# K's per-head transpose moved from TensorE and ScalarE to VectorE and DMA, and its products moved up to two groups later

## The chip, the cores and the metric

One Trainium2 chip, one core of it. The metric is the device time of one execution in microseconds, the median of several runs. The profile is one execution on the same core.

## What is computed

A linear-attention block and a feed-forward block over 2048 tokens of width 512, in float32:

```python
xn = _layernorm(x)                      # x: (1, 2048, 512)
q = elu(heads(xn @ Wqk + bqk)); k = q   # 16 heads of 32
v = silu(xn @ Wv + bv);  u = silu(xn @ Wu + bu)
kv  = einsum('bhnd,bhne->bhde', k, heads(v))   # a 32x32 matrix per head, summed over all tokens
out = einsum('bhnd,bhde->bhne', q, kv)
s = (u * _layernorm(out, ln_g, ln_b)) @ Wo + bo
g = silu(ffn(xn))                       # silu(xn @ Wg.T) * (xn @ Wup.T), then @ Wdown.T, hidden width 2048
x + s * g
```

K and Q are the same array, since both use Wqk. `kv` sums over tokens, so a matmul for it needs K with tokens on the partitions, while the projections leave K with its features on the partitions. That is why K is transposed at all.

## The kernel before

**Tiles.** The 2048 tokens are four tiles of 512 (`NT = 4`, `t` or `i`), worked on in two passes `p` of two tiles. A pass computes twenty *groups* of 256 output features of the hidden arrays: K0, K0+1 (K, which is also Q), U0, U0+1 (u), and then gate(p,c) and up(p,c) for eight pieces `c` of the feed-forward block. A group covers both tiles of the pass and is done by Strassen's scheme: seven products instead of eight, each of two k-steps, and each k-step is three matmuls (`product`: hi by hi, hi by lo, lo by hi, which makes float32 accuracy out of rounded operands). So a product is 6 matmuls and a group is 42. PSUM banks 0 to 3 (BA, BB, BD, BC) take the products; banks 4 to 7 take everything else: v, the down projection, kv, and before the change K's transposes.

**How a group hangs together.** `run_group` waits by product. The fifth product adds onto BA and needs `p1_done`, ScalarE's `snapshot` of BA. The sixth needs `u3_done` (VectorE's two `u_sums`). The seventh adds onto BC and needs `c22_done`, with which VectorE has drained BC. The blocks C22, C21, C12 are drained by VectorE (`u_blocks`, `gate_blocks`, `up_blocks`), C11 by ScalarE or VectorE. U's blocks go to `hb` (U0) and `g` (U0+1), get their silu there, and are stored to `u_dram` by `store_u(p, 0)` and `store_u(p, 1)`. The gate's blocks go to `g` as well, so the C22 of gate(p,0) waits for the landing of `store_u(p, 1)` (`u_stored[1]`).

**Weights.** In pass 0 each group's weights are loaded raw (`load_raw`), summed and rounded by GpSimd and ScalarE into the ring `wop_hi`/`wop_lo` of two slots, and stored for pass 1 (`store_ops`, eight DMAs, 1.84 MB in all). `weight_his` of a group on ScalarE reuses the slot of two groups before and so waits for all eight stores of that group (`ops_stored`). On ScalarE `weight_his(gate(p,1))` stands ahead of `snapshot(up(p,0))`. In pass 1 the operands are loaded back (`load_ops`, 1.84 MB a group) as soon as their slot is free.

**Queues.** Every DMA is issued by SyncE, in program order, into one hardware queue over 16 DMA engines. The order in `block.sync` is written out by hand; a wait in it holds back every later DMA.

**K's way to kv before.** K of tile `t` lies in `half_of(rb, t % 2)`. `transpose_k(t)` on TensorE makes 16 transposes of 128x128 into banks 4 to 7, `k_nats(t)` on ScalarE copies the four banks to SBUF (`knat_home(t)`: a half of `ra` for tiles 0 and 1, of `f` for tiles 2 and 3). `accumulate_kv(t)` makes 64 small matmuls (32x32; the trace records 128 for a tile) into bank 4 or 5, and `kv_add(t)` on VectorE adds the bank to `kvblk`. TensorE's order in a pass is: U0, transpose_k(2p), U0+1, accumulate_kv(2p), transpose_k(2p+1), gate(p,0), accumulate_kv(2p+1), up(p,0), gate(p,1), the down projection, up(p,1) and so on.

## Time and profile before

| | us |
|---|---|
| median of 3 runs | 692.27 (691.77 to 693.53) |
| profiled execution, whole time | 692.08 |
| profiled execution, span from first to last instruction | 690.3 |
| TensorE busy in the span | 680.4 (99%) |
| VectorE busy | 489.8 (71%) |
| ScalarE busy | 277.6 (40%) |
| GpSimd busy | 333.5 (48%) |
| DMA, share of 16 engines | 67.7% |

Times in the trace are counted from the start of the span. Pass 0's U groups lie at 54 to 75 us, pass 1's at 362 to 383 us. DMA is not evenly loaded: its share is near 1 from 58 to 94 us and from 372 to 392 us, and lower in most other places. The median and the profiled execution differ by 0.19 us.

### The profile page before, as it was taken

Reading aid. Unit: us, or ns where it says so; the run is one execution under the profiler, and the core shown is the slowest. Engines: PE = TensorE matmul, PEld = TensorE weight load, DVE = VectorE, ACT = ScalarE, POOL = GpSimd, SP = SyncE. Lnnn points to the kernel's source line nnn. Section 1 sums busy time; section 2 is a strip of 40 time slices with the busy share of each in tenths; the row PEclk is TensorE's granted clock in tenths of the full one; section 3 lists DMA queues with packets and bytes.
Section 4 is the critical chain, followed back from the end, with each engine's and each line's share of the span. In section 5 each row is a group of like instructions: output and inputs, shape, how many; then the busy total and the mean of one; then the engine's idle time right before and its main releaser. Section 6 shows DMA issues by size and latency. Waiting matters only on the chain.

```text
span 690.3 us, 10369 instructions
## 1 busy us (share of the span) xinstructions
PE 680.4 (99%) x3624; PEld 563.6 (82%) x3624; DVE 489.8 (71%) x751; ACT 277.6 (40%) x477; POOL 333.5 (48%) x310
## 2 busy tenths in 40 slices
PE   8999999999999999999999999999999999999997
PEld 7778788888887788888888878888888888888886
DVE  6795365667579568778554366878797788969884
ACT  4578744345243434345455422225042313341340
POOL 4568679696778959782000004224050404134542
PEclk9999999999999999999999999999999999999999
DMA  6159987997848667460688865649595965724683
GB/s 233 57 208 349 355 290 259 310 397 268 306 134 295 233 227 270 176 221 33 214 305 290 295 231 161 232 149 359 155 318 174 373 213 177 259 78 147 250 315 143
DMA packets 99027, 163.25 MB, mean 236 GB/s; under 512 B 9888, under 2 KB 47008, under 8 KB 96160
## 3 DMA queue, kind: packets, MB, share of 16 engines
q1 hardware_dynamic: 98976, 162.58, 67.7%
q8 instruction: 30, 0.49, 0.3%
q14 instruction: 21, 0.17, 0.1%
HBM read 94.12 MB, written 68.43 MB: 235 GB/s over the span
## 4 chain that ended last, share of the span: by engine, by line
PE 89%; DVE 8%; issue 2%; DMA 1%; ACT 1%; SPq 0%; POOL 0%; DVEq 0%; ACTq 0%; POOLq 0%
PE bank L1637 28%; PE bank L1639 28%; PE bank L1638 28%; PE bank L1841 2%; PE bank L1850 1%; PE bank L1771 1%; PE bank L1760 1%; DMA raw<-in_w_v 1%; DVE stats L1176 1%; DVE f L1508 1%; DVE hb L1351 1%; DVE hb L1410 1%; DVE xt_lo L1276 1%; DVE ra L1228 0%; DVE xt_lo L1531 0%
## 5 line engine op out<-in xcount | busy, mean ns | idle before, releaser
L1637 PE MATMUL bank<-xt_hi,wop_hi 128*128 128x512 f32 x352 | 138.0, 392 | 1.3 <-DVE u L1334 1.1
L1639 PE MATMUL bank<-xt_hi,wop_lo 128*128 128x512 f32 x352 | 137.0, 389 | 0.0
L1638 PE MATMUL bank<-xt_lo,wop_hi 128*128 128x512 f32 x352 | 137.0, 389 | 0.0
L1637 PE MATMUL bank<-xb_hi,wop_hi 128*128 128x512 f32 x272 | 106.6, 392 | 0.0
L1639 PE MATMUL bank<-xb_hi,wop_lo 128*128 128x512 f32 x272 | 105.9, 389 | 0.0
L1638 PE MATMUL bank<-xb_lo,wop_hi 128*128 128x512 f32 x272 | 105.9, 389 | 0.0
L741 POOL TENSOR_TENSOR hb<-hb 128x512 f32<-128x512 f32 x7 | 11.3, 1615 | 179.5 <-DVE hb L1433 179.5
L1063 ACT ACTIVATE h_hi<-hb 128x512 fp32r<-128x512 f32 x57 | 34.3, 631 | 126.1 <-DVE hb L1410 125.2
L1637 PEld LDWEIGHTS bank<-xt_hi,wop_hi 128*128 128x128 f32 x352 | 66.1, 188 | 16.3 <-DVE u L1334 2.3
L1637 PE MATMUL bank<-h_hi,wd 128*128 128x512 f32 x200 | 78.2, 391 | 0.1
L1638 PE MATMUL bank<-h_lo,wd 128*128 128x512 f32 x200 | 77.8, 389 | 0.0
L1639 PE MATMUL bank<-h_hi,wd 128*128 128x512 f32 x200 | 77.8, 389 | 0.0
L1639 PEld LDWEIGHTS bank<-xt_hi,wop_lo 128*128 128x128 f32 x352 | 66.1, 188 | 13.8
L1638 PEld LDWEIGHTS bank<-xt_lo,wop_hi 128*128 128x128 f32 x352 | 66.1, 188 | 13.3
L1351 DVE TENSOR_TENSOR g<-bank,u 128x512 f32<-128x512 f32 x54 | 36.9, 688 | 38.4 <-PE bank L1639 37.0
L1508 DVE TENSOR_TENSOR f<-f,bank 128x512 f32<-128x512 f32 x64 | 43.7, 684 | 28.1 <-PE bank L1639 28.0
L1490 DVE TENSOR_TENSOR f<-f,bank 128x512 f32<-128x512 f32 x90 | 58.6, 684 | 4.5
L1637 PEld LDWEIGHTS bank<-xb_hi,wop_hi 128*128 128x128 f32 x272 | 51.1, 188 | 11.0 <-DVE g L1351 0.5
L1639 PEld LDWEIGHTS bank<-xb_hi,wop_lo 128*128 128x128 f32 x272 | 51.0, 188 | 10.7
L1638 PEld LDWEIGHTS bank<-xb_lo,wop_hi 128*128 128x128 f32 x272 | 51.1, 188 | 10.3
L1329 DVE TENSOR_TENSOR u<-bank,u 128x512 f32<-128x512 f32 x40 | 27.5, 686 | 44.3 <-PE bank L1639 36.8
L695 POOL TENSOR_TENSOR wop_lo<-wsum,wop_hi 128x512 fp32r<-128x512 f32 x40 | 53.7, 1364 | 0.0
(158 smaller groups left out, 1265.6 us busy)
## 6 DMA issues: line engine op xcount, KB each, us to landing
ops_dram<-wop_hi SPq DMA_DIRECT2D x60, 256.0 KB, 4.5
ops_dram<-wop_lo SPq DMA_DIRECT2D x60, 256.0 KB, 4.5
wop_hi<-ops_dram SPq DMA_DIRECT2D x60, 256.0 KB, 3.4
wop_lo<-ops_dram SPq DMA_DIRECT2D x60, 256.0 KB, 4.4
raw<-in_w_in SPq DMA_DIRECT2D x20, 512.0 KB, 4.1
wd<-seven_dram SPq DMA_DIRECT2D x7, 896.0 KB, 6.1
raw_down<-in_w_down SPq DMA_DIRECT2D x8, 512.0 KB, 5.5
q_dram<-rb SPq DMA_DIRECT2D x4, 1024.0 KB, 6.6
```

Of the source, the lines that this page charges most:

```text
L695: pool.tensor_tensor(wop(wop_lo, gamma, op, ops), src, f32(wop(wop_hi, gamma, op, ops)), ALU.subtract)\
L741: pool.tensor_tensor(h_sum(T3), b22, b12, ALU.subtract).then_inc(ht_sum, 1)
L1063: act.activation(h_hi[:, i, :], hb[:, i, :], ACT.Copy).then_inc(h_rounded, 1)
L1176: dve.bn_stats(stats[:, n % 2, b, :], source).then_inc(ln_stats, 1)
L1329: dve.tensor_tensor(u2[:, :], bank[BB][:, :], u2[:, :], ALU.add).then_inc(u2_done, 1)
L1351: return dve.tensor_tensor(dst, bank[psum][:, :], u[:, :], ALU.add)
L1490: dve.tensor_tensor(dst, dst, bank[4 + b][:, :], ALU.add).then_inc(f_added, 1)
L1508: dve.tensor_tensor(f[:, n, :], f[:, n, :], source, ALU.add).then_inc(f_added, 1)
L1637: pe.matmul(out, w[0], a[0], start=first, stop=False, skip_group_check=onto)
L1638: pe.matmul(out, w[0], a[1], start=False, stop=False, skip_group_check=onto)
L1639: return pe.matmul(out, w[1], a[0], start=False, stop=last, skip_group_check=onto)
L1841: last = pe.matmul(bank[4 + b][:, m * P:(m + 1) * P], half_of(ra, 0)[:, m, b * P:(b + 1) * P], kvblk[:, m, :], start=True, stop=True)
```

## The change

Each tile's K is transposed by VectorE in 32x32 blocks (`dve.transpose`, 128x512 at a time, four for a tile), which turns each block but leaves it on its own group of 32 partitions. One DMA of 1 MB stores the tile to the new scratch array `turn_dram`, and four DMAs of 256 KB, each to 32 partitions, load it back with the blocks on the partitions where they belong. TensorE's 64 transposes and ScalarE's 16 copies go. The scratch round trip is 4.2 MB stored and 4.2 MB loaded in all, half of it in each pass.

```diff
+            def turn_store(n, region, stored):
+                sp.dma_start(turn_dram[n].rearrange("g p x -> p g x"), region).then_inc(stored, 16)
+
+            def turn_load(n, region, loaded):
+                for g_ in range(P // DH):
+                    own = slice(g_ * DH, (g_ + 1) * DH)
+                    sp.dma_start(region[own, :, :], turn_dram[n][g_].rearrange("(g p) x -> p g x", p=DH)).then_inc(loaded, 16)
+
+            def turn_store_k(t):
+                sp.wait_ge(k_turned, NK * (t + 1))
+                turn_store(t, knat_home(t), k_turn_stored[t])
+
+            def turn_load_k(t):
+                sp.wait_ge(k_turn_stored[t], 16)
+                turn_load(t, knat_home(t), k_turn_loaded[t])
...
                 store_u(p, 1)
+                turn_store_k(2 * p)
+                turn_store_k(2 * p + 1)
                 if p == 0:
                     next_weights(gate(0, 1))
+                    turn_load_k(0)
...
                         next_weights(up(0, c + 1))
+                        if c == 0:
+                            turn_load_k(1)
...
                         next_weights(gate(1, c + 1))
+                        if c == 0:
+                            turn_load_k(2)
+                            turn_load_k(NT - 1)
...
-                k_nats(2 * p)
...
-                k_nats(2 * p + 1)
...
                 c22(gamma, home[:, BLOCK_22, :])
+                k_turn(2 * p + j, range(0, 1))
                 c21(gamma, home[:, BLOCK_21, :])
+                k_turn(2 * p + j, range(1, 2))
                 c12(gamma, home[:, BLOCK_12, :])
+                k_turn(2 * p + j, range(2, NK))
+
+            def k_turn(t, which):
+                dve.wait_ge(k_done, 8 * (t // 2 + 1))
+                if t >= 2:
+                    dve.wait_ge(g_stored, 32)
+                for m in which:
+                    dve.transpose(knat_home(t)[:, :, m * P:(m + 1) * P].rearrange("p g (b n) -> p g b n", b=NB),
+                                  half_of(rb, t % 2)[:, m, :].rearrange("p (b g n) -> p g b n", b=NB, n=DH)).then_inc(k_turned, 1)
...
                 one_product(gamma, 5, BD, A22, 5, False)
+                if at_sixth:
+                    at_sixth()
                 pe.wait_ge(c22_done, gamma + 1)
                 one_product(gamma, 6, BC, S4, 6, False)
...
-                transpose_k(2 * p)
                 run_group(group(p, U0 + 1))
-                accumulate_kv(2 * p)
-                transpose_k(2 * p + 1)
                 run_group(gate(p, 0))
-                accumulate_kv(2 * p + 1)
-                run_group(up(p, 0))
+                run_group(up(p, 0), at_sixth=lambda: accumulate_kv(2 * p))
...
-                    run_group(gate(p, c))
+                    run_group(gate(p, c), at_sixth=(lambda: accumulate_kv(2 * p + 1)) if c == 1 else None)
```

`kv_add(2p)` moves on VectorE to behind the blocks of up(p,0), and `kv_add(2p+1)` to behind C22 of gate(p,1). In pass 1 the first load of Q and of u for the attention stage moves later on SyncE to fit. The rest of the schedule stands.

SyncE in pass 0, from the last store of U0+1's weights on. `u_dram<-g` is `store_u(0, 1)`, `raw<-in_w_in` loads the weights of gate(0,1), and the `ops_dram` rows behind it store those of gate(0,0). Before:

```order
52 L418 DMA ops_dram<-wop_hi 128x256 [waits w_split]
53 L418 DMA ops_dram<-wop_lo 128x256
54 L508 DMA u_dram<-g 128x2x512 [waits c11_done,u_done]
55 L508 DMA u_dram<-g 128x2x512
56 L491 DMA raw<-in_w_in 128x1024 [waits w_split]
57 L418 DMA ops_dram<-wop_hi 128x512 [waits w_split]
```

After:

```order
54 L507 DMA u_dram<-g 128x2x512 [waits c11_done,u_done]
55 L507 DMA u_dram<-g 128x2x512
56 L511 DMA turn_dram<-ra 128x4x512 [waits k_turned] x2
57 L490 DMA raw<-in_w_in 128x1024 [waits w_split]
58 L417 DMA ops_dram<-wop_hi 128x512 [waits w_split]
59 L417 DMA ops_dram<-wop_lo 128x512
60 L417 DMA ops_dram<-wop_hi 128x512 [waits w_split]
61 L417 DMA ops_dram<-wop_lo 128x512
62 L417 DMA ops_dram<-wop_hi 128x512 [waits w_split]
63 L417 DMA ops_dram<-wop_lo 128x512
```

Two stores of 1 MB each now stand between u's stores and gate(0,0)'s weight stores.

SyncE at the same place in pass 1, where `wop_hi<-ops_dram` loads weights; the four `prod_done` waits belong to gate(1,1). After (before, the rows of `turn_dram` are not there, and the load of Q follows at once):

```order
323 L507 DMA u_dram<-g 128x2x512
324 L511 DMA turn_dram<-f 128x4x512 [waits k_turned] x2
325 L433 DMA wop_hi<-ops_dram 128x512 [waits prod_done]
326 L433 DMA wop_lo<-ops_dram 128x512
327 L433 DMA wop_hi<-ops_dram 128x512 [waits prod_done]
328 L433 DMA wop_lo<-ops_dram 128x512
329 L433 DMA wop_hi<-ops_dram 128x256 [waits prod_done]
330 L433 DMA wop_lo<-ops_dram 128x256
331 L433 DMA wop_hi<-ops_dram 128x512 [waits prod_done]
332 L433 DMA wop_lo<-ops_dram 128x512
333 L516 DMA f<-turn_dram 32x4x512 [waits k_turn_stored2]
334 L516 DMA f<-turn_dram 32x4x512 x3
```

The weights of gate(1,1) and both stores now stand ahead of the load of tile 2's turned K.

TensorE in pass 0, at the first `accumulate_kv`. Before, between U0+1 and gate(0,0):

```order
283 L1639 MATMUL bank<-xb_hi,wop_lo 128x512
284 L1771 MATMUL bank<-f,ra 32x32 [waits v_done,knat_done]
285 L1771 MATMUL bank<-f,ra 32x32 x63
286 L1760 MATMUL bank<-ident,rb 128x128 [waits knat_done,k_done]
287 L1760 MATMUL bank<-ident,rb 128x128 x11
```

After, ahead of the seventh product of up(0,0):

```order
359 L1661 MATMUL bank<-xt_hi,wop_lo 128x512
360 L1783 MATMUL bank<-f,ra 32x32 [waits v_biased,v_done,k_turn_loaded0]
361 L1783 MATMUL bank<-f,ra 32x32 x63
362 L1659 MATMUL bank<-xb_hi,wop_hi 128x512 [waits w_split,c22_done]
363 L1660 MATMUL bank<-xb_lo,wop_hi 128x512
```

The transposes are gone, the kv products moved by almost two groups, and they wait for a DMA instead of ScalarE's copies.

## Rows read from the trace of the kernel before

**Rows 1.** Page, part 1: busy us, share of the span, instructions of TensorE.
```profile
PE 680.4 (99%) x3624; PEld 563.6 (82%) x3624; DVE 489.8 (71%) x751; ACT 277.6 (40%) x477; POOL 333.5 (48%) x310
```

**Rows 2.** TensorE's longest wait for another engine: us in total, times, longest us.
```profile
PE bank L1644 <- POOL ident L772: 1.6, 1, 1.6
```

**Rows 3.** Timeline of TensorE, pass 0: start us, length, line, shape, count.
```profile
63.51 1.91 PE L1760 MATMUL bank<-ident,rb 128*128 128x128 f32 x16
65.17 0.48 PE L1637 MATMUL bank<-xb_hi,wop_hi 128*128 128x512 f32 x1
...
77.01 2.03 PE L1760 MATMUL bank<-ident,rb 128*128 128x128 f32 x16
78.79 0.48 PE L1637 MATMUL bank<-xb_hi,wop_hi 128*128 128x512 f32 x1
```

**Rows 4.** Timeline of TensorE, pass 1, the same columns.
```profile
371.89 1.91 PE L1760 MATMUL bank<-ident,rb 128*128 128x128 f32 x16
373.56 0.48 PE L1637 MATMUL bank<-xb_hi,wop_hi 128*128 128x512 f32 x1
...
382.95 0.39 PE L1639 MATMUL bank<-xb_hi,wop_lo 128*128 128x512 f32 x1
...
385.04 1.53 PE L1760 MATMUL bank<-ident,rb 128*128 128x128 f32 x12
...
387.19 0.48 PE L1637 MATMUL bank<-xb_hi,wop_hi 128*128 128x512 f32 x1
```

**Rows 5.** Stretches: busy us of each engine, granted clock, DMA share, GB/s.
```profile
76.00:90.00 14.00, 13.30 (x207) 11.13 (x204) 4.72 (x10) 9.45 (x19) 10.93 (x12) 1.00 0.98 332
374.00:392.00 18.00, 17.80 (x207) 14.82 (x206) 5.65 (x11) 7.48 (x14) 0.00 (x0) 1.00 1.00 361
...
84.00:86.00 2.00, 2.00 (x11) 1.65 (x10) 0.69 (x1) 0.61 (x2) 2.00 (x3) 1.00 1.05 404
```

**Rows 6.** Timeline of SyncE's DMA issues, pass 0.
```profile
74.89 0.92 SPq L418 DMA_DIRECT2D ops_dram<-wop_lo  x1
76.47 0.88 SPq L508 DMA_DIRECT2D u_dram<-g  x2
...
84.78 0.44 SPq L418 DMA_DIRECT2D ops_dram<-wop_lo  x1
```

**Rows 7.** DMA issues: count, KB, us to landing; around 77.4, then 84.8 us.
```profile
u_dram<-g SPq DMA_DIRECT2D x1, 512.0 KB, 5.2
...
ops_dram<-wop_lo SPq DMA_DIRECT2D x1, 128.0 KB, 4.3
```

**Rows 8.** Timeline of ScalarE, pass 0: weight_his of gate(0,1), snapshot of up(0,0).
```profile
89.91 0.62 ACT L852 ACTIVATE wop_hi<-raw 128x512 fp32r<-128x512 f32 x1
90.78 0.63 ACT L855 ACTIVATE wop_hi<-wsum 128x512 fp32r<-128x512 f32 x1 [0.26 <-POOL wsum L684]
91.68 0.63 ACT L861 ACTIVATE wop_hi<-wsum 128x512 fp32r<-128x512 f32 x1 [0.27 <-POOL wsum L686]
...
92.53 0.58 ACT L929 ACTIVATE u<-bank 128x512 f32<-128x512 f32 x1
```

**Rows 9.** Timeline of VectorE, pass 1: C21 of U0, C22 of gate(1,0).
```profile
370.73 0.69 DVE L1351 TENSOR_TENSOR hb<-bank,u 128x512 f32<-128x512 f32 x1 [1.96 <-PE bank L1639]
...
393.56 0.69 DVE L1351 TENSOR_TENSOR g<-bank,u 128x512 f32<-128x512 f32 x1 [1.23 <-DMA u_dram<-g]
```

**Rows 10.** DMA issues around 386.7 us: the second store of u.
```profile
u_dram<-g SPq DMA_DIRECT2D x1, 512.0 KB, 7.0
```

**Rows 11.** Groups by shape of VectorE: count, busy us, mean ns.
```profile
L1487 DVE COPY f<-bank 128x512 f32<-128x512 f32 x8 | 5.1, 684 | 0.0
...
L1531 DVE TENSOR_TENSOR xt_lo<-ra,xt_hi 128x512 fp32r<-128x512 f32 x4 | 4.7, 1228 | 0.0
```

**Rows 12.** Timeline of TensorE at the start: the same matmul, early and later.
```profile
1.55 3.91 PE L1644 MATMUL bank<-ident 128*128 128x128 f32 x20 [1.55 <-POOL ident L772]
...
7.58 1.50 PE L1644 MATMUL bank<-ident 128*128 128x128 f32 x12
```

More of the change, by code:

```diff
@@ L60, in build @@
         q_dram = scratch("q_dram", (NT, P, NK, TILE))
+        turn_dram = scratch("turn_dram", (2 * NT, P // DH, P, TILE))
         u_dram = scratch("u_dram", (NT, P, NK, TILE))
@@ L177, in build @@
         k_done = sem("k_done")
-        knat_ready = sem("knat_ready")
-        knat_done = sem("knat_done")
+        k_turned = sem("k_turned")
+        k_turn_stored = [sem(f"k_turn_stored{t}") for t in range(NT)]
+        k_turn_loaded = [sem(f"k_turn_loaded{t}") for t in range(NT)]
         kv_ready = sem("kv_ready")
@@ L600, in _ @@
                             sp.dma_start(half_of(ra, j), xT[:, :, (2 + j) * TILE:(3 + j) * TILE]).then_inc(xt_ready[j], 16)
-                    if p == 1 and c == 0:
-                        sp.wait_ge(kv_added, 1 + NT)
-                        for j in range(2):
-                            sp.wait_ge(q_stored[j], 32)
-                            sp.wait_ge(u_stored[j], 64)
-                        sp.dma_start(half_of(ra, 0), q_dram[0]).then_inc(q_loaded, 16)
                     s = c // 2
@@ L627, in _ @@
                         load_ops(up(p, c + 1))
+                    if p == 1 and c == 0:
+                        sp.wait_ge(kv_added, NT)
+                        for j in range(2):
+                            sp.wait_ge(q_stored[j], 32)
+                            sp.wait_ge(u_stored[j], 64)
+                        sp.dma_start(half_of(ra, 0), q_dram[0]).then_inc(q_loaded, 16)
                     if p == 1 and c % 2 == 0 and 2 <= c <= 6:
@@ L1032, in u_silus @@
                 in_place(BLOCK_12, c12_done)
-            def k_nats(t):
-                if t == 0:
-                    act.wait_ge(x_split, 2 * NB)
-                    act.wait_ge(t_split, 4)
-                if t == 2:
-                    act.wait_ge(g_stored, 32)
-                for b in range(NB):
-                    act.wait_ge(knat_ready, NB * t + b + 1)
-                    act.activation(knat_home(t)[:, b, :], bank[nat_bank(t, b)][:, :], ACT.Copy).then_inc(knat_done, 1)
             def gate_silus(gamma):
@@ L1567, in _ @@
                 u_blocks(p, 1)
-                kv_add(2 * p)
                 u_sums(gate(p, 0))
                 gate_blocks(gate(p, 0))
-                kv_add(2 * p + 1)
                 u_sums(up(p, 0))
                 up_blocks(NCP * p, up(p, 0))
+                kv_add(2 * p)
                 for c in range(1, NCP):
@@ L1582, in _ @@
                     else:
-                        gate_blocks(gate(p, c))
+                        gate_blocks(gate(p, c), (lambda: kv_add(2 * p + 1)) if c == 1 else None)
                     if by_seven(C - 1):
@@ L1753, in transpose_k @@
                     pe.wait_ge(f_added, sums(NCP, 0))
-                else:
-                    pe.wait_ge(knat_done, NB * t)
-                for b in range(NB):
-                    if t % 2 == 1 and nat_bank(t, b) == kv_bank(t - 1):
-                        pe.wait_ge(kv_added, t + 1)
-                    for m in range(NK):
-                        last = pe.transpose(bank[nat_bank(t, b)][:, m * P:(m + 1) * P],
-                                            half_of(rb, t % 2)[:, m, b * P:(b + 1) * P], ident[:, :])
-                    last.then_inc(knat_ready, 1)
-            def accumulate_kv(t):
-                pe.wait_ge(knat_done, NB * (t + 1))
-                pe.wait_ge(v_done, NB * (t + 1))
                 for m in range(NK):
```

12 lines of the change are left out of this document (6 added, 6 removed).

## Prediction

> **What bounds the kernel now.** I read the page first: TensorE is busy in 99% of the span [rows 1], and its longest wait for another engine is 1.6 us, at the very start [rows 2]. So its instruction stream is the time, and whatever leaves the stream is gained, as long as nothing makes it wait. Then the timeline around K's transposes [rows 3, 4], and then the DMA: its 16 engines are full from 76 to 90 us (share 0.98) and from 374 to 392 us (share 1.00) [rows 5]. These are the two places where the change adds traffic. So the second question is who waits for a landing there: ScalarE and VectorE do, closely [rows 6 to 10].
>
> **What is removed.** 64 transposes. By start to start they take 65.17 - 63.51 = 1.66 and 78.79 - 77.01 = 1.78 us in pass 0 [rows 3], 373.56 - 371.89 = 1.67 and 387.19 - 385.04 = 2.15 us in pass 1 [rows 4]. Sum 7.3 us. All of it is on the path, since TensorE waits for nothing. ScalarE's 16 copies go too; they hid behind TensorE and give nothing. The kv products only move: same count, same cost.
>
> **What is added on VectorE.** Sixteen transposes of 128x512, none in this trace. The nearest rows are a copy of that shape, 0.68 us, and the slowest two-input operation of it, 1.23 us [rows 11]. One stands ahead of C21, where VectorE has 1.96 us idle [rows 9]; the others follow where nobody waits within 2 us. Either value hides; I take 0.68 and a cost of nothing. The transposes of U0+1 end near 75 us, ahead of the moment when SyncE reaches them.
>
> **What is added on DMA, pass 0.** I keep the time axis of before. One product is 6 matmuls; a group of 42 takes from 373.56 to 382.95 plus a last step, so 9.5 us and 1.36 us a product [rows 4]. After the change U0+1 starts at 63.5, gate(0,0) at 73.0 us. The landing that gates it does not come sooner: u's second store was issued at 76.9 and landed 5.2 us later, at 82.1 [rows 6, 7]. SyncE was still issuing until 75.8 (74.89 + 0.92) and was free for only 0.6 us before this store [rows 6], so it can come at most 0.6 us earlier, and likely less with a full queue.
>
> First stall: gate(0,0)'s C22 needs that landing, and the seventh product needs C22. TensorE is there at 73.0 + 6 x 1.36 = 81.2; C22 is out at 82.3 to 82.9 (82.1 less 0 to 0.6, plus 0.1, plus 0.69). About **1.4 us**.
>
> Second stall, the large one. The two turned stores, 2.1 MB, are queued ahead of gate(0,0)'s weight stores. At the 361 GB/s of a full stretch [rows 5] they take 5.8 us. The last weight store landed at 84.78 + 4.3 = 89.1 us [rows 6, 7]; now 5.8 later, less 0.6 for the earlier issue and 0.3 for the little idle time that was there: 94.0. ScalarE's `weight_his(gate(0,1))` waits for it, and could start at 89.9 before [rows 8], so 0.8 us of slack was all there was. Behind it in ScalarE's order stands `snapshot(up(0,0))`. From the start of the one to the end of the other it took 93.11 - 89.91 = 3.2 us, 0.5 of it waits for GpSimd that will be over [rows 8], so 2.7: `p1_done` at 96.7. TensorE wants it at the fifth product of up(0,0): 82.6 + 1.36 + 4 x 1.36 = 89.4. It stands for **7.2 us**. Tile 0's load, 1.05 MB behind the weight stores (2.9 us), lands at 96.9 and the seventh product is reached at 99.4, so that one is covered; it costs if the loads run at half the rate or less.
>
> **What is added on DMA, pass 1.** gate(1,0) starts at 371.9 + 9.5 = 381.4 and its seventh product is reached at 389.6. Its C22 started at 393.56 in the trace, released by u's second store [rows 9], which landed 7.0 us after its issue near 386.5 [rows 10], behind a queue full since 372. Earlier requests do not empty a full queue sooner. So C22 is out at 394.3: **4.7 us**. Before, TensorE came to this product at 395.5 and never saw that wait. The removal only lays it bare.
>
> The queue behind u's store now holds 2.1 MB of turned stores, gate(1,1)'s weights of 1.84 MB and tile 2's load of 1.05 MB: 5.8 + 5.1 + 2.9 = 13.8 us at 361 GB/s, after 393.5: landed at 407.3. TensorE reaches the seventh product of up(1,0) at 394.3 + 1.36 + 6 x 1.36 = 403.9, where the kv products of tile 2 need it: **3.4 us**. Tile 3's load has a whole group more and is covered. At 404 GB/s, the best of these stretches [rows 5], it would be 1.9 us.
>
> **The last wait.** `kv_add(2p+1)` (four operations of 0.3 us and the hops) must be through before the down projection takes the bank, and only one product (1.36 us) covers it: 0.15 us in each pass, **0.3**.
>
> **Sum.** 692.1 - 7.3 + 1.4 + 7.2 + 4.7 + 3.4 + 0.3 = **701.8 us**, made against the profiled execution, 0.2 us under the median of before. The gain is on the path and real; the waits that it uncovers and lengthens are more than twice as large.
>
> **Rivals.**
>
> *The stores pass beside the rest.* If the queue has room that the share of 0.98 hides, the turned stores delay nothing. Then the second stall starts from 88.5 instead of 94.0 and is 1.7 us, and tile 2's load lands at 401.5, in time: 692.1 - 7.3 + 1.4 + 1.7 + 4.7 + 0.3 = 692.9, no change. If u's stores also land earlier by as much as TensorE is ahead (1.7 us), the first and third stall shrink to 0.8 and 3.0: 690.6. To be clearly faster, gate(0,0)'s stores must land before 90 us and u's second store in pass 1 before 392. Against it: 7.0 us from issue to landing [rows 10]. Chance 0.1.
>
> *Loads to 32 partitions run at half the rate.* No row shows such a load; the rows bound it only from above. At half of 361 GB/s tile 2's load takes 5.8 us instead of 2.9, and the fourth stall is 6.3: 704.7. In pass 0 tile 0's load would land at 99.8 against 99.4, nearly covered. Chance 0.2. The Trainium skill says so: SBUF — State Buffer, Door 1 (the DMA port swizzle), gives partitions 0 to 31 only 8 of the 16 ports and 189 GB/s at 1 MiB against 328 for all 128 partitions. Nothing above rests on it.
>
> *TensorE slows after a stall.* Its granted clock is 1.00, that is 2.4 GHz, in every stretch read here [rows 5], but it never stood longer than 1.6 us. At the start, after standing, 20 small matmuls took 3.91 us (0.20 each), and later 12 took 1.50 (0.13) [rows 12]. If 3 us behind the long stall run at half speed, that costs 1.5 us: 703.3; behind two stalls 3.0: 704.8. Chance 0.2. The Trainium skill, TensorE: Matmul & The Clock Gate, rules for kernel authors, warns of idle gaps that put the clock back to its half level; by that rule the long stall would do it.
>
> *VectorE's transposes are slow.* Above about 1.9 us each, C21 of the U groups comes late and each group pays the excess; at 2.5 us some 2 us over the four: 704. Chance 0.05.
>
> **How the numbers follow.** The forecast has 0.45. Its own range is 698.5 (404 GB/s, less the full 0.6 us at the first stall) to 703. The range of 8 in 10 goes from 696, half-way to the first rival, to 707, slow loads and one slow clock together. Bound for no change is 0.3% of 692.3, about what a measurement can tell: 690.2 to 694.3. The first rival falls into it or below, so faster 0.04, same 0.08; the rest is slower, 0.88.
>
> **What would show it.** In the changed trace: ScalarE's `weight_his(gate(0,1))` starts near 94 us, released by `ops_dram<-wop`; TensorE idle about 7 us ahead of the fifth product of up(0,0), put down to ScalarE's `u`; C22 of gate(1,0) at 393 to 394 released by `u_dram<-g`; a stand ahead of tile 2's kv products behind `turn_dram`. Wrong would be: a landing of gate(0,0)'s stores under 90 us, no idle of TensorE above 2 us, or transposes over 1.9 us.

## The result and the profile after

| | before | after |
|---|---|---|
| median us (runs) | 692.75 (4) | 710.46 (4) |
| lowest to highest | 691.77 to 693.53 | 709.01 to 712.94 |
| profiled execution, its span | 692.1, 690.3 | 709.07, 707.3 |
| mean granted clock | 1.00 | 0.985 |

The ratio is 1.0257, 95% interval 1.0237 to 1.0277: slower by 2.6%, 17.7 us. The forecast was 701.8 us and the range ended at 707. Slower was right, the size was not: 9.7 us forecast from the profiled execution, 17.0 measured there.

The page, part 1, as in [rows 1]. 64 transposes have left TensorE, and its busy time has nevertheless risen by 1.3 us: matmuls that stayed have become longer.

```profile
PE 681.7 (96%) x3560; PEld 562.5 (80%) x3560; DVE 501.1 (71%) x767; ACT 269.1 (38%) x461; POOL 334.4 (47%) x310
```

TensorE's waits (us in total, times, longest); before, the longest for another engine was 1.6 us [rows 2].

```profile
PE bank L1659 <- ACT u L953: 6.6, 1, 6.6
PE bank L1659 <- DVE g L1363: 5.8, 2, 4.7
PE bank L1783 <- issue: 3.6, 2, 2.5
PE bank L1783 <- DMA f<-turn_dram: 2.4, 1, 2.4
```

The timeline of TensorE at these places. In brackets stands the idle time ahead and what ended it. A *stall* here is idle time that another engine or a DMA ended, a *hole* is idle time that the profile puts down to `issue`, with nothing that TensorE waited for.

```profile
82.53 0.50 PE L1659 MATMUL bank<-xb_hi,wop_hi 128*128 128x512 f32 x1 [1.06 <-DVE g L1363]
...
96.19 0.79 PE L1659 MATMUL bank<-xb_hi,wop_hi 128*128 128x512 f32 x1 [6.56 <-ACT u L953]
96.78 0.63 PE L1660 MATMUL bank<-xb_lo,wop_hi 128*128 128x512 f32 x1
...
99.55 0.39 PE L1661 MATMUL bank<-xt_hi,wop_lo 128*128 128x512 f32 x1
...
115.31 0.25 PE L1783 MATMUL bank<-f,ra 128*32 128x32 f32 x2 [2.46 <-issue]
...
116.66 0.63 PE L1660 MATMUL bank<-xb_lo,wop_hi 128*128 128x512 f32 x1
...
404.13 0.79 PE L1659 MATMUL bank<-xb_hi,wop_hi 128*128 128x512 f32 x1 [4.70 <-DVE g L1363]
404.72 0.63 PE L1660 MATMUL bank<-xb_lo,wop_hi 128*128 128x512 f32 x1
...
410.35 0.39 PE L1659 MATMUL bank<-xt_hi,wop_hi 128*128 128x512 f32 x1
...
419.07 1.36 PE L1783 MATMUL bank<-ra,f 128*32 128x32 f32 x128 [2.40 <-DMA f<-turn_dram]
420.37 0.80 PE L1659 MATMUL bank<-xb_hi,wop_hi 128*128 128x512 f32 x1
420.96 0.63 PE L1660 MATMUL bank<-xb_lo,wop_hi 128*128 128x512 f32 x1
```

All four stalls of the forecast are there. Behind the three longer ones, and behind a hole of 2.46 us that nobody forecast, a matmul takes 0.63 us and the next starts 0.43 later, where 0.39 and 0.23 are usual. The stretches say why: the granted clock (the number ahead of DMA share and GB/s) falls towards 0.5, the 1.2 GHz level, and comes back to 1.00.

```profile
90.00:95.00 5.00, 0.00 (x0) 0.00 (x0) 0.00 (x0) 1.32 (x3) 2.40 (x4) 0.75 1.04 307
95.00:100.00 5.00, 3.81 (x10) 3.04 (x11) 3.57 (x5) 1.74 (x5) 5.00 (x6) 0.57 1.04 315
...
115.00:120.00 5.00, 4.69 (x15) 3.73 (x16) 2.52 (x6) 2.15 (x4) 4.73 (x7) 0.66 1.04 413
...
405.00:410.00 5.00, 5.00 (x13) 3.84 (x13) 0.69 (x1) 1.72 (x4) 0.00 (x0) 0.51 1.06 403
410.00:415.00 5.00, 5.00 (x24) 4.08 (x23) 2.19 (x4) 0.25 (x1) 0.00 (x0) 1.00 1.08 241
415.00:420.00 5.00, 2.60 (x116) 1.99 (x117) 3.67 (x6) 1.80 (x3) 0.00 (x0) 1.00 1.08 275
420.00:425.00 5.00, 5.00 (x57) 4.03 (x45) 1.53 (x3) 0.12 (x1) 0.00 (x0) 0.66 1.01 257
```

What the clock costs, by counting: from 404.13 to 410.35 there are 15 matmuls in 6.22 us; at the usual pace they take 0.34 + 14 x 0.227 = 3.52, so 2.70 are lost. The same count gives 1.43 behind 96.19, 1.61 from 116.29 and 1.46 from 420.37: 7.2 us.

The ledger on the profiled executions: 7.3 less for the transposes; stalls 1.06 + 6.56 + 4.70 + 2.40 = 14.7; the clock 7.2; the holes put down to issue in the kv products, 2.46 and 1.14 for 0.69 and 1.06 before, 1.8. Sum +16.4 of 17.0 us.

The timeline of ScalarE ahead of the second stall, the counterpart of [rows 8]:

```profile
93.68 0.63 ACT L876 ACTIVATE wop_hi<-raw 128x512 fp32r<-128x512 f32 x1 [8.10 <-DMA ops_dram<-wop_lo]
95.56 0.57 ACT L953 ACTIVATE u<-bank 128x512 f32<-128x512 f32 x1
```

And that of VectorE: one of the 16 transposes, and C22 of gate(0,0) and of gate(1,0), released by u's second store, as in [rows 9]:

```profile
61.93 0.69 DVE L1402 STREAM_TRANSPOSE ra<-rb 128x512 f32<-128x512 f32 x1
81.78 1.29 DVE L1363 TENSOR_TENSOR g<-bank,u 128x512 f32<-128x512 f32 x2 [3.60 <-DMA u_dram<-g]
...
403.38 1.29 DVE L1363 TENSOR_TENSOR g<-bank,u 128x512 f32<-128x512 f32 x2 [7.23 <-DMA u_dram<-g]
```

SyncE, the counterpart of [rows 6]. Tile 2's and tile 3's loads stand behind gate(1,1)'s weights, whose last pair is issued only when product 7 of gate(1,0) lets it, at 407.

```profile
76.47 2.38 SPq L511 DMA_DIRECT2D turn_dram<-ra  x2
...
89.33 0.70 SPq L417 DMA_DIRECT2D ops_dram<-wop_lo  x1
...
407.45 0.43 SPq L433 DMA_DIRECT2D wop_lo<-ops_dram  x1
407.93 3.76 SPq L516 DMA_DIRECT2D f<-turn_dram  x8
```

### The profile page after: what moved, and what is told of

The parts are those of the page before. It is cut to its first block, busy times and chain, and to the rows that moved or that the text cites. A ratio compares the mean times of both kernels' runs of the same rounds, so it can differ in the third digit from the quotient of the medians.

```text
span 707.3 us, 10261 instructions
## 1 busy us (share of the span) xinstructions
PE 681.7 (96%) x3560; PEld 562.5 (80%) x3560; DVE 501.1 (71%) x767; ACT 269.1 (38%) x461; POOL 334.4 (47%) x310
## 4 chain that ended last, share of the span: by engine, by line
PE 77%; DVE 5%; DMA 3%; issue 1%; SPq 1%; ACT 0%; POOL 0%; DVEq 0%; ACTq 0%
PE bank L1659 25%; PE bank L1661 24%; PE bank L1660 24%; PE bank L1853 2%; DMA f<-turn_dram 1%; DMA u_dram<-g 1%; PE bank L1862 1%; PE bank L1783 1%; SPq L417 1%; DVE f L1531 1%; DMA ops_dram<-wop_lo 1%; DVE ra L1240 0%; DVE xt_lo L1554 0%; DVE ra L1243 0%; DVE rb L1211 0%
## 5 line engine op out<-in xcount | busy, mean ns | idle before, releaser
L1659 PE MATMUL bank<-xb_hi,wop_hi 128*128 128x512 f32 x272 | 109.4, 402 | 12.3 <-ACT u L953 6.6
L1661 PE MATMUL bank<-xb_hi,wop_lo 128*128 128x512 f32 x272 | 108.1, 397 | 0.0
L1660 PE MATMUL bank<-xb_lo,wop_hi 128*128 128x512 f32 x272 | 108.0, 397 | 0.0
```

The lines of the kernel that those rows point to most:

```text
L1659: pe.matmul(out, w[0], a[0], start=first, stop=False, skip_group_check=onto)
L1660: pe.matmul(out, w[0], a[1], start=False, stop=False, skip_group_check=onto)
L1661: return pe.matmul(out, w[1], a[0], start=False, stop=last, skip_group_check=onto)
```

## The experiments

Ratios are against runs of the kernel before on the same chip, with a 95% interval in brackets. Where two versions are compared, their profiled executions are compared place by place, and the medians over all; stalls in pass 0 differ by 1 to 3 us between executions of the same code there, so single profiles are read for what waits for what, and medians for sizes.

**1. The removal alone.** The kernel before without the transposes and ScalarE's copies, then also with pass 1's second u blocks in a buffer of their own (`raw`). Both leave out the turning of K: the kv products read K as it lies, in as many and as large matmuls.

```diff
-                transpose_k(2 * p)
-                k_nats(2 * p)
-                transpose_k(2 * p + 1)
-                k_nats(2 * p + 1)
```
```diff
-                home = (hb, g)[j]
+                home = (hb, raw if p else g)[j]
```

> The kernel before without the 64 transposes and 16 copies, kv products in their old places from K as it lies (so kv is wrong), and no turned DMAs at all. It is what the removal alone can give. Theory 'u's second store lays a wait bare': TensorE comes to the seventh product of gate(1,0) at 391.5 and C22 comes out at 394.3, a stand of 2.8 us, and about 687.6 us in all. Rival 'the removal is gained whole': 684.8 us, no stand in gate(1,0).

> The kernel before without K's 64 transposes and ScalarE's copies (the kv products take K unturned, so kv and y are wrong), and with the blocks of U0+1 in pass 1 in a buffer of their own, so that C22 of gate(1,0) does not wait for u's second store. Without that second edit the removal left a wait of 3.46 us at 393.4 and 1.2 us of lower clock, and measured 690.95 in its profile instead of 684.8. Theory (the removal's missing gain is this wait, the clock behind it and two holes of instruction supply of 1.45 and 0.70 us in the kv products): now 4.7 us less, 686 to 687 us, with the holes left. Rival (the queue, full there, only moves the wait to the next landing, gate(1,1)'s weight stores): 689 to 691 us.

Without transposes: 692.16 us, ratio 0.9977 (0.9960 to 0.9993), profiled 690.95, a gain of 1.1 us (profiled executions) to 1.6 us (ratio) for 7.3 removed. The wait for u's second store stands bare:

```profile
393.40 0.80 PE L1635 MATMUL bank<-xb_hi,wop_hi 128*128 128x512 f32 x1 [3.46 <-DVE g L1349]
```

With the buffer: 687.76 us, ratio 0.9920 (0.9889 to 0.9951), profiled 685.06. The forecast's arithmetic, 692.1 - 7.3 = 684.8, comes out in that execution, granted clock 1.00. It is the fastest of six, which go up to 690.34; by the ratio the gain is 5.5 us, and the interval, 3.4 to 7.7 us, holds the 7.3. By the ratios the second edit is worth 0.57%, 3.9 us. So the 7.3 us are real where nothing makes TensorE wait, and more than half of them were not to be had without that second edit. The removal needs a slack that the kernel did not have.

**2. The clock.** Filler matmuls into a free bank where TensorE stands; first too many (44 and 30), then fitted (28 and 18).

```diff
+                if gamma == up(0, 0):
+                    pe.wait_ge(v_biased, 2 * NB)
+                    keep_warm(28)
                 pe.wait_ge(p1_done, gamma + 1)
...
+                if gamma == gate(1, 0):
+                    pe.wait_ge(f_added, sums(NCP, 0))
+                    keep_warm(18)
                 pe.wait_ge(c22_done, gamma + 1)
```

> The changed kernel with small matmuls of the identity into an unused bank in the two longest stands: 44 ahead of the fifth product of up(0,0), 30 ahead of the seventh of gate(1,0). Theory 'the clock falls behind a long stand': the granted clock stays 1.00 behind these two, where it was 0.57 and 0.51, and the matmuls behind them take 0.39 instead of 0.63 us; that is worth 1.5 + 2.8 = 4.3 us, so about 705 us; the two falls behind the kv products stay. Rival 'the slow matmuls come from something else (the full DMA queue, the switch of operands)': 709 or slower, with matmuls of 0.63 us in the same places.

> The changed kernel with filler matmuls into a bank that is free, in the two long stalls only: 28 ahead of the fifth product of up(0,0) and 18 ahead of the seventh of gate(1,0), at 0.23 us each 6.4 and 4.1 us against stalls of 6.56 and 4.70, so that they end where the stall ends. They start where the stall starts. It computes the same. Theory (TensorE's lower clock behind these two stalls costs about 1.5 and 2.8 us): the products behind them run at 0.39 and 0.48 us from the first, the mean granted clock rises from 0.985 to about 0.995, and the time falls by 4 us against the changed kernel, to 705 to 706.5 us. Rival (the slow matmuls are slow for another reason, such as their operands' supply next to the DMA): durations there stay 0.63 and 0.79 us and the time stays at 709 to 710 us.

Filler records are two to a matmul. 44 and 30: 708.5 us (1.0218, 1.0199 to 1.0236); the fillers ran 3.3 and 1.7 us past the moment at which TensorE could have gone on. Fitted: 708.13 (1.0212, 1.0175 to 1.0249), some 2 to 3 us under the changed kernel, where 4 were expected; that interval overlaps the changed kernel's 1.0237 to 1.0277, so the time alone does not prove the gain. The matmuls behind both stalls run at full speed:

```profile
399.60 4.18 PE L1666 MATMUL bank<-ident 128*128 128x128 f32 x36
404.99 0.50 PE L1659 MATMUL bank<-xb_hi,wop_hi 128*128 128x512 f32 x1 [1.21 <-DVE g L1363]
405.33 0.39 PE L1660 MATMUL bank<-xb_lo,wop_hi 128*128 128x512 f32 x1
...
420.90 1.93 PE L1789 MATMUL bank<-ra,f 128*32 128x32 f32 x128 [6.09 <-DMA f<-turn_dram]
```

The last row tells where the rest went: TensorE comes to tile 2's product at 414.8 instead of 416.7 and stands there 6.09 us, not 2.40. That load lands when it lands, at 419 to 421 us in both. So it is TensorE's standing, and not the DMA beside it, that slows the matmuls behind these two stalls: with the DMA share still at 1.03 and 1.05 they run at full speed once fillers bridge the stall. How long a stall has to be is not shown; experiment 4 has one of 3.04 us that the clock outlives.

**3. The bytes.** Same DMAs, 32 of 512 columns each, in the stores and in the loads. The other 15/16 of K are not moved, and kv is computed from what lies there.

```diff
-turn_dram[n].rearrange("g p x -> p g x"), region)
+turn_dram[n].rearrange("g p x -> p g x")[:, :, 0:32], region[:, :, 0:32])
```

> The changed kernel, but each turned store and load moves 32 of 512 columns (1/16 of the bytes, the same number of DMAs), so kv is computed from K that is mostly not moved. Theory 'added bytes in a full queue': gate(0,0)'s weight stores land near 89 us again instead of 93.6, the stand ahead of the fifth product of up(0,0) falls from 6.6 us to about 2, the stand ahead of tile 2's kv products is gone, those behind u's second store (1.1 and 4.7 us) stay, and with fewer long stands the lower clock costs at most 3 us: about 695 us. Rival 'TensorE simply comes too early for the waits of the stores of before, the bytes matter little': 705 or more, with the 6.6 us stand in place.

700.0 us (1.0088, 1.0067 to 1.0110), between the 695 expected and the rival's 705: 10 us of the 17.7 hang on the bytes. The wait for ScalarE falls from 6.56 to 1.94 us and the one for the turned load is gone. The one for u's second store in pass 1 is 5.58: that landing does not depend on the turned traffic behind it. As long as the removal is kept, the price of this wait, 5.6 us and the lower clock behind it, stays.

**4. The order of the stores in pass 0.** The turned stores behind gate(0,0)'s weight stores.

```diff
+                if p == 0:
+                    next_weights(gate(0, 1))
                 turn_store_k(2 * p)
                 turn_store_k(2 * p + 1)
                 if p == 0:
-                    next_weights(gate(0, 1))
                     turn_load_k(0)
```

> The changed kernel with pass 0's two turned stores put behind the load of gate(0,1)'s weights and gate(0,0)'s weight stores. Theory 'ScalarE's snapshot waits behind the weight stores' landing': weight_his(gate(0,1)) starts near 89 us, the stand ahead of the fifth product of up(0,0) falls to about 2 us and keeps the clock, but tile 0's load now lands near 97 to 98 us, and the seventh product waits for it from about 94: a stand of 3 to 4 us there. Sum about 4 us better than the changed kernel with the clock, 705 us. Rival 'the order of these DMAs does not matter because the bytes are the same': 709 us, the sum of both stands again above 7 us and the lower clock behind one.

711.47 us (1.0247, 1.0221 to 1.0273), no gain; the rival held. The wait for ScalarE is 3.04 us, and a new one ahead of tile 0's product takes its place. Here the order only chose who waits.

```profile
93.87 0.50 PE L1660 MATMUL bank<-xb_hi,wop_hi 128*128 128x512 f32 x1 [3.04 <-ACT u L954]
...
101.27 1.93 PE L1784 MATMUL bank<-f,ra 128*32 128x32 f32 x128 [4.29 <-DMA ra<-turn_dram]
```

The first of these two stalls left the clock alone: the matmuls from 93.87 us on take 0.50 and 0.40 us, and the granted clock from 94 to 98 us is 1.00. In the changed kernel a stall of 2.40 us was followed by the lower clock. The hole of 2.47 us at 118.07 in this execution left the clock at 1.00 too, while one of 2.46 us in the changed kernel did not. So the length of a stall does not by itself tell whether the clock falls.

**5. The wait for u's store in pass 1**, taken out of the changed kernel by the same edit as in experiment 1.

> The changed kernel, but in pass 1 the blocks of U0+1 and with them the source of u's second store lie in a buffer of their own, so C22 of gate(1,0) does not wait for u_dram<-g to land. It computes the same. Theory (this wait alone costs 4.70 us of stall at 404.13 and some 2.8 us of lower clock behind it, 404 to 410): the stall is gone, the matmuls there stay at 0.39 and 0.48 us instead of 0.63 and 0.79, and the time falls by 7.5 us against the changed kernel, less what the later stand at tile 2's turned load (2.40 us) grows by, since TensorE now comes there earlier. SyncE issues that load as soon as the last product of gate(1,0) is through, 4.7 us or more earlier as well, so that stand keeps its size: about 702 to 703 us. Rival (the full queue sets when that load lands): the stand grows by about 4.7 us and takes the gain back: 707 to 709 us.

711.64 us (1.0252, 1.0213 to 1.0291): nothing. The stall of 4.70 us is gone and TensorE comes to tile 2's product 7.3 us sooner, for this:

```profile
421.28 1.94 PE L1783 MATMUL bank<-ra,f 128*32 128x32 f32 x128 [11.92 <-DMA f<-turn_dram]
```

The rival holds, and more: the load lands at 421, 2 us later than in the changed kernel. SyncE came to it at 407.19 against 407.93; it spent the time between on issuing into a full queue (2.47 us for the two turned stores, then single issues of 2.12 and 1.99 us where 0.43 is usual). So pass 1's real limit is this landing. The wait for u's store lay in its shadow: taken out alone, it bought nothing.

**6. The rate of that load.** In the changed kernel the DMA share is 1.08 from 410 to 420 us, but only 241 to 275 GB/s move. The loads write 32 partitions each. First each load writes 128 partitions of other data, in another order than the kv products want:

```diff
-                    sp.dma_start(region[own, :, :], turn_dram[n][g_].rearrange("(g p) x -> p g x", p=DH))
+                    sp.dma_start(region[:, g_, :], turn_dram[n][g_])
```

> The changed kernel, but each of the four turned loads of a tile writes all 128 partitions of one quarter of the buffer, the same bytes in as many DMAs, instead of 32 partitions of the whole of it. What arrives is not in the order that the kv products want, so kv and y are wrong; nothing else differs. Theory A (DMAs that write 32 partitions run slower; the stretch 410 to 420 us of the changed kernel moved 241 to 275 GB/s at a DMA share of 1.08, against about 400 elsewhere): the rate there is about 400, tile 2's load lands at least 2 us earlier, the stand of 2.40 us ahead of the kv products and the lower clock behind it (1.5 us) are gone: 706 to 707 us. Theory B (the queue is simply full): the rate and the landing stay, within 0.5 us, and the time stays at 709 to 711 us.

704.28 us (1.0159, 1.0123 to 1.0194), 6.2 under the changed kernel. The same stretch:

```profile
410.00:415.00 5.00, 5.00 (x23) 4.14 (x22) 1.71 (x3) 0.60 (x1) 0.00 (x0) 0.99 1.03 383
415.00:420.00 5.00, 5.00 (x145) 4.04 (x145) 4.15 (x7) 1.80 (x3) 0.00 (x0) 1.00 1.04 381
```

The wait for the load and the clock behind it are gone (2.40 + 1.46 us). The other 2.3 us of the medians' difference are not placed; in pass 0 the stretch from 105 to 110 moves 401 GB/s, not 294. So the prediction's rival of slow loads is shown in kind. The Trainium skill, SBUF — State Buffer, Door 1 (the DMA port swizzle), expects it, 189 GB/s against 328; here it is some 260 against 380 in stretches with other transfers among them, so less than a factor of two.

Then the right data, 128 partitions wide: the source is now a slice of four blocks of 32 rows.

```diff
-                    sp.dma_start(region[own, :, :], turn_dram[n][g_].rearrange("(g p) x -> p g x", p=DH))
+                    sp.dma_start(region[:, g_, :], turn_dram[n][:, own, :])
```

> The changed kernel, but each of a tile's four turned loads brings one quarter of the tokens for all 128 partitions instead of all tokens for 32 partitions: the same bytes in the same number of DMAs, in packets of 2 KB. It computes the same. Theory (DMAs that write 32 partitions run at 240 to 280 GB/s with the 16 DMA engines full, wide ones at 380 to 400): 6 us less than the changed kernel, as with the wide loads of other data, so 704 to 705 us; no wait for f<-turn_dram; 380 GB/s and more in 410 to 420 us. Rival (the 6 us came from something else in that run): 709 to 711 us.

> The changed kernel with both edits in pass 1: the blocks of U0+1 in a buffer of their own, and the turned loads 128 partitions wide. It computes the same. Alone, the first gave nothing (the 4.7 us that C22 no longer waited came back as 11.9 instead of 2.4 us ahead of tile 2's kv product, with the lower clock behind), the second 6 us. Theory (the loads' rate sets that landing): SyncE reaches the loads at 407 as before, the load lands at about 413 to 414 instead of 421, TensorE is there at 409.4, stands 4 us instead of 5.3 + 0 and loses about 1.5 us to the clock: 2 to 3 us less than with wide loads alone, 701 to 703 us. Rival (what is queued ahead sets the landing): the stand is 7 us or more, and the time stays at 704 to 706 us.

724.33 us (1.0444, 1.0422 to 1.0466), 14 us more; with u's buffer 724.03, the same. Theory and rival were both wrong, for a third reason. While these loads run alone, the DMA share is a quarter:

```profile
110.00:115.00 5.00, 5.00 (x14) 3.93 (x14) 1.98 (x3) 0.26 (x1) 0.00 (x0) 0.60 0.26 101
...
425.00:430.00 5.00, 0.11 (x1) 0.00 (x0) 2.49 (x4) 0.91 (x2) 0.00 (x0) 0.80 0.26 102
```

0.26 of 16 engines are 4, and the source's outermost dimension is 4. No other size was tried here. The Trainium skill, DMA: Bandwidth & Descriptors, section "Why a DMA increments its semaphore by 16 and not by 1", states that the number of engines is the largest up to 16 that divides the outermost dimension of both sides; the trace agrees.

Last, the cut moved to the stores: four that read 32 partitions each, and loads of 128 partitions from plain rows.

```diff
+                for q in range(P // DH):
+                    own = slice(q * DH, (q + 1) * DH)
+                    sp.dma_start(turn_dram[n][q].rearrange("(g p) x -> p g x", p=DH), region[own, :, :])
...
+                for q in range(P // DH):
+                    sp.dma_start(region[:, q, :], turn_dram[n][q])
```

> The changed kernel with the cut into 32 partitions moved from the loads to the stores: each tile is stored by four DMAs that read 32 partitions each, and loaded by four that write 128 partitions from plain rows in DRAM. It computes the same. Theory A (only what is written to SBUF through 32 partitions is slow, or the loads' place in the queue is what counts): stores at 360 to 400 GB/s, the loads too, and the time is that of the wide loads with other data, 704 to 705 us. Theory B (a DMA that reads 32 partitions is as slow as one that writes them, 240 to 280 GB/s): the queue is as long in sum, but what it delays now stands ahead of gate(0,0)'s weight stores, so the stall at the fifth product of up(0,0) grows from 6.6 to about 9 to 10 us and gate(1,1)'s weights come later: 709 to 714 us.

708.51 us (1.0212, 1.0181 to 1.0243). No wait for the load is left in pass 1, but the stores now run slowly, and they stand ahead of the weight stores. The stretch in which they run:

```profile
85.00:90.00 5.00, 4.35 (x20) 3.27 (x18) 0.00 (x0) 0.31 (x1) 1.67 (x2) 1.00 0.96 238
```

And, in TensorE's timeline, the matmul that pays:

```profile
99.77 0.79 PE L1660 MATMUL bank<-xb_hi,wop_hi 128*128 128x512 f32 x1 [10.41 <-ACT u L954]
```

Theory B held: reading 32 partitions is as slow as writing them. The time is 0.5 us below its 709.

**7. The holes in the kv products.** Tile 1's and tile 3's 128 small matmuls in two halves, around the sixth product.

```diff
-run_group(gate(p, c), at_sixth=(lambda: accumulate_kv(2 * p + 1)) if c == 1 else None)
+run_group(gate(p, c), at_sixth=(lambda: accumulate_kv(2 * p + 1, (2, 3))) if c == 1 else None,
+                      at_fifth=(lambda: accumulate_kv(2 * p + 1, (0, 1))) if c == 1 else None)
```

> The changed kernel, but the 128 small matmuls of the kv product of tile 1 and of tile 3 are cut in two halves, one ahead of the sixth product of the group and one behind it, as 64 and 64. It computes the same. Theory (the holes of 2.46 us at 112.8 and 1.14 at 432.7, put down to issue, come because TensorE runs through its short instructions faster than they are supplied next to a full DMA queue; six or twelve matmuls of 0.39 us between the halves give the supply time): the holes shrink below 0.7 us, the lower clock behind the first (1.6 us) goes, and the time falls by 3 to 5 us against the changed kernel, to 706 to 707 us. Rival (the hole sits at a fixed place of the instruction stream, whatever runs there): a hole of the same length stays, 709 to 711 us.

709.24 us (1.0239, 1.0202 to 1.0276). The holes shrink as expected, pass 1's to nothing:

```profile
113.94 0.73 PE L1785 MATMUL bank<-f,ra 128*32 128x32 f32 x61
115.08 0.25 PE L1785 MATMUL bank<-f,ra 128*32 128x32 f32 x3 [0.41 <-issue]
```

The rival is half right as well: the hole sits 125 matmuls into this product as it sat 126 in before, and with 28 fillers ahead it sat 116 into tile 0's (3.13 us). So its place belongs to the instruction stream. The time fell by 1.2 us, not 3 to 5, which is within the intervals: tile 2's stall was 4.34 in this execution.

The traces show what a hole ends on. The page lists a DMA queue of the kind `instruction`, q8, with 29 transfers in 707 us, 0.48 MB, so 16 KB each. In the twenty profiled executions, before and after among them, there are 32 holes at a kv product, 0.39 to 4.04 us long. The matmul behind each of them starts 2.0 to 3.0 us after such a transfer appears in the trace. So the length of a hole is how long before that moment TensorE had run out. That it had run out of instructions fits well, but no experiment moved such a transfer. That a full DMA queue makes holes longer is not shown: with 1/16 of the turned bytes (experiment 3) the time from transfer to matmul is 2.0 to 2.3 us, as elsewhere.

**8. One pass, and versions that might beat both.** Pass 0 as before, pass 1 changed; then tuned: u's buffer, turned stores and loads behind gate(1,1)'s weights, both kv products after its sixth product. The edit from the first to the second, in part:

```diff
-                if p == 1:
-                    turn_store_k(2 * p)
-                    turn_store_k(2 * p + 1)
...
+                            turn_store_k(2)
+                            turn_store_k(3)
                             turn_load_k(2)
...
-run_group(up(p, 0), at_sixth=(lambda: accumulate_kv(2 * p)) if p else None)
+run_group(up(p, 0))
...
-at_sixth=(lambda: accumulate_kv(2 * p + 1)) if c == 1 and p else None)
+at_sixth=(lambda: (accumulate_kv(2), accumulate_kv(3))) if c == 1 and p else None)
```

> Pass 0 as in the kernel before (TensorE transposes K, ScalarE copies it), pass 1 as in the changed kernel. It computes the same. Read from the changed trace against the one before, start of the same matmul against start: pass 0's part of the change costs 9.6 us net and pass 1's 7.4 us. Theory (the two parts are independent, each has its own full queue): 692.1 + 7.4 = about 699.5 us, ratio about 1.010. Rival (pass 0's extra traffic pushes work into pass 1 as well, or the other way): below 696 or above 703 us.

> Pass 0 as in the kernel before. Pass 1: K turned as in the changed kernel, but the blocks of U0+1 in a buffer of their own (no wait for u_dram<-g), the turned stores and loads behind gate(1,1)'s weights in SyncE's order, and both kv products after the sixth product of gate(1,1), a group later. It computes the same. Theory (what costs is a landing that is waited for at a fixed place; the 32 removed transposes of pass 1 are 3.8 us on the path): with a later place and no store ahead of the weights nothing waits, 692.1 - 3.8 + 0.5 to 1.5 for supply holes in 256 small matmuls in a row: 689 to 690 us. Rival (2.1 MB out and 2.1 MB in, at 240 to 280 GB/s while 32 partitions are written, some 14 us of a full queue, are still late at gate(1,1)'s sixth product, or delay the weights of up(1,1) or gate(1,2)): a stall of 3 us and more and the lower clock behind it, 693 to 700 us.

Pass 1 alone: 701.95 us (1.0135, 1.0095 to 1.0175), so either pass costs about half. Tuned: 696.69 (1.0042, 1.0020 to 1.0064). Two waits for the turned loads, 1.60 and 3.44 us, and a hole of 2.14 remain; the rival held. Four variants of it: wide loads with the four-block source, once with the kv products apart; the cut in the stores; tile 3's product behind the seventh.

> Pass 0 as in the kernel before, pass 1 as in the tuned version (u's blocks in a buffer of their own, turned stores and loads behind gate(1,1)'s weights, both kv products after the sixth product of gate(1,1)), and the turned loads 128 partitions wide. It computes the same. Theory: the tuned version stood 5.0 us for the two tiles' loads, 2.1 us for instruction supply and lost about 2 us to the lower clock behind them; at full rate tile 2's load lands about 2.5 us sooner than the 411.05 at which it was waited for and tile 3's about 4 us sooner than 415.8, against an arrival of TensorE at 409.5 and 410.8. So 1 us of wait is left, no stand long enough for the clock, and 696.8 - 4 - 2 = about 691 us, 689.5 without the supply hole: ratio 0.995 to 0.998. Rival (the landing is set by the queue ahead, not by the loads' own rate): 694 to 697 us.

> As the tuned version with wide loads, but tile 2's kv product stands ahead of gate(1,1)'s sixth product and tile 3's behind it, so that six matmuls of the product lie between them. It computes the same. Theory (256 small matmuls in a row outrun their supply, 2.14 us of hole in the tuned version): the hole is gone, but tile 2's load is wanted 1.36 us sooner, at 408.1, and may just be late by up to 0.5 us: 689 to 690.5 us. Rival (the landing decides): a wait of over 1.5 us ahead of tile 2's product and no gain against the version without the split.

> The tuned version (pass 0 as before; in pass 1 u's blocks in a buffer of their own, turned stores and loads behind gate(1,1)'s weights, both kv products after the sixth product of gate(1,1)), with the same cut: four stores of 32 partitions, four plain loads of 128. It computes the same. Theory A (reading 32 partitions is at full rate): tile 2's load lands 2 us sooner and tile 3's 4 us sooner than in the tuned version (411.05 and 415.8), 5 us of wait shrink to 1, the clock stays: 690 to 692 us, ratio 0.995 to 0.999. Theory B (reading them is slow too): the stores land some 2.5 us later, the loads are issued later by as much and take less: the same landing, 695 to 697.5 us.

> The tuned version with 32-partition loads as it was, but tile 3's kv product stands behind the seventh product of gate(1,1) instead of ahead of it, so six matmuls lie between the two kv products. It computes the same. Theory (the landing of the turned load is fixed, at about 415.8, and 256 small matmuls in a row outrun their supply): the wait for tile 3 falls from 3.4 to 2.0 us, the hole of 2.14 us closes to under 1: 693.5 to 695 us against 696.7. Rival (the wait only moves, and VectorE, which adds kv behind it, holds back C21 of gate(1,1)): 696 to 698 us.

710.6 (1.0241) and 709.38 (1.0229) for the first two, which fail as in experiment 6. With the cut in the stores 694.02 us, ratio 0.9994 (0.9975 to 1.0013): no difference from the kernel before, and a time between what its two theories gave. The waits for landings have shrunk to 0.97 us, and the hole has taken their place:

```profile
408.91 1.30 PE L1818 MATMUL bank<-ra,f 128*32 128x32 f32 x128
411.18 0.83 PE L1818 MATMUL bank<-ra,f 128*32 128x32 f32 x73 [0.97 <-DMA f<-turn_dram]
416.04 0.97 PE L1818 MATMUL bank<-ra,f 128*32 128x32 f32 x55 [4.04 <-issue]
```

With tile 3's product later 697.07 (1.0050, 1.0034 to 1.0067), no gain: its wait is 2.00 us, the hole still 2.71, and VectorE's late `kv_add` holds the down projection up for another 1.37. No version that computes the same is faster than the kernel before.

## Why the prediction was right and wrong

- **What bounds, and the removal.** Right: 7.3 us were on the path. Experiment 1 gives 685.06 in its fastest execution, where 684.8 was worked out, and 5.5 us of gain by the ratio, with an interval that holds 7.3.
- **VectorE's transposes.** Right: 0.69 us each, taken as 0.68, nobody waits.
- **First stall, 1.4 us.** Measured 1.06.
- **Second stall, 7.2 us.** Measured 6.56. `weight_his(gate(0,1))` started at 93.68 us, forecast 94.0, released by the weight store, and the snapshot ended at 96.1, forecast 96.7. Experiment 3 confirms the cause, the bytes ahead of it. That the size fits to 0.6 us is in part luck: the same place, with the same code up to it, stood 9.13 us in experiment 5's execution and 5.88 in experiment 7's.
- **Third stall, 4.7 us.** Measured 4.70, released by u's store. The step said that earlier requests do not empty a full queue sooner, and the trace bears that out. Counted from where TensorE comes to the seventh product of gate(1,0), 389.6 forecast and 399.4 seen, u's stores were issued 1.4 us sooner than in the kernel before, at 394.58 against 386.07, and their landing came no sooner. The exact hit is luck: other versions with this wait stood 4.5 to 5.6 us.
- **Fourth stall, 3.4 us.** Measured 2.40, by another path. Counted from the seventh product of gate(1,0), forecast at 394.3 and seen at 404.13, the load landed 14.9 us later instead of 13.0: it ran at 260 GB/s, which the sum had only as a rival. TensorE was there 12.5 us later instead of 9.6, slowed by the clock. Two misses that hide each other.
- **The last wait, 0.3 us.** Not seen: TensorE waits nowhere for `kv_add`.
- **The sums.** The terms of the second stall give 96.7 - 89.4 = 7.3 and not 7.2, those of the fourth 3.5 and not 3.4, and the low end of the forecast's own range comes to 699.1 and not 698.5. None of this changes the outcome.
- **The step that failed: the clock left out of the sum.** The forecast knew it as a rival, at 1.5 us a stall and 3.0 at most for two. It was four places and 7.2 us: 1.4 to 2.7 each, one behind a stall of 2.4 us and one behind a hole. Experiment 2 shows the mechanism for the two long stalls. Three stalls of 3.4 us and more were in the sum, and [rows 12] had shown the slow matmul, so a term for the clock belonged beside them. That it is as large as all that the forecast missed, 17.0 - 9.7 = 7.3 us, is chance: the stalls and the last wait came out 2.3 us smaller than forecast, the holes 1.8 us larger, and 0.6 us are not placed. The Trainium skill, TensorE: Matmul & The Clock Gate, warns of idle gaps in "Why this matters for your kernels"; the four places agree in kind, and the stall of 3.04 us in experiment 4, after which the clock stayed at 1.00, does not.
- **The other miss: the kv products "only move: same count, same cost".** Moved, their holes grew by 1.8 us, from 0.69 and 1.06 to 2.46 and 1.14, and behind the longer one the clock fell as well.
- **The range.** Its upper end took one slow clock and slow loads together. Slow loads and the slow clock were treated as alternatives, each with its own small chance; both came, the clock at four places. They were not rivals but companions.

## What to carry to other kernels

When an edit uncovers a wait of some microseconds on TensorE, price the stall and, in the same term, the slow matmuls that may follow it: here 1.4 to 2.7 us each, behind idle times of 2.4 to 6.6. Give that term a range down to nothing, since one stall of 3.04 us cost none. Before moving work from a saturated engine to a DMA queue, look for the fixed landings behind it: here 7.3 us of transposes were paid for with 8.4 MB more (four tiles, 1.05 MB out and in) in stretches at a share of 1.0, and most edits that removed one wait met the next landing. Give a DMA all 128 partitions, and look at the outermost dimension of both its sides: here 4 on one side cost 14 us.

## What the runs showed of the hardware

- Loads that write 32 partitions keep the 16 DMA engines at a share of 1.08 while they move 241 to 275 GB/s; stores that read 32 partitions do the same at 238 (share 0.96). With loads of 128 partitions the same stretches, 410 to 420 us, move 383 and 381.
- A source with an outermost dimension of 4 leaves the share at 0.26 and 102 GB/s.
- After a hole of 2.46 us within small matmuls the granted clock falls, though TensorE had worked until then; the matmuls from 116.66 us on take 0.63 us. After a hole of 2.47 us and after a stall of 3.04 us in experiment 4 it stays at 1.00.
- In a run of small matmuls there can be a hole at a fixed place of the instruction stream, 0.4 to 4.0 us long. In all 32 cases the matmul behind it starts 2.0 to 3.0 us after a 16 KB transfer of the queue `instruction` appears. That TensorE waits for these instructions fits, and was not tested.
